# Layer 2's coarse filters made and split four row pairs at a time, and copied into place beside the products

## The edit

The 17 row pairs are made in five sets, four of four pairs (every second coarse row, so that the pairs of a set are neighbouring slices of the padded map `YE`) on 128 partitions, and a lone one of one pair. A set's high part is copied from PSUM by ScalarE, the rest is subtracted by VectorE, the middle part is a copy by ScalarE, and the low part a subtraction by VectorE (sets 0 and 1) or GpSimd (the others). They lie in `thirds`, in the space of the third chunk of layer 3's weights `WP`, so that this chunk's load is issued later, after tile 8's stack. From there copies of 32 x 576 values take the parts to `WT`: column 0 by ScalarE (high) and VectorE (middle, low) before the first tile, and columns 1 to 8 by ScalarE, six copies each, before and between the tiles; TensorE waits at each odd tile for its column. The lone set is made beside the first tiles.

```diff
...
-    NAP = S2 + 1
     GROUPS = TapGroups((2, 2, 2, 2, 1))
     NS = 8
-    NW = 4
     LAG = 5
-    CUT = ((0, 5), (5, TAPS))
+    HALF = TAPS * C // 2
     T = R[:, 0:HR, :]
     XY = R[:, C:2 * C, :]
     G, WT, U, YE, tok, ident, gsum = image
...
         def sem(name):
             return named("d_" + name)
-        REST = R[0:32, HR:HR + NW * TAPS * C // W, :].rearrange("p a b -> p (a b)").rearrange("p (n t c) -> p n t c", n=NW, t=TAPS)
-        MID = sb("MID", [32, NW, TAPS, C], BF16)
+        SETS = ((0, 4), (8, 4), (1, 4), (9, 4), (16, 1))
+        NSET = len(SETS)
+        LONE = NSET - 1
+        thirds = WP[:, CHP * 2:CHP * 3, :].rearrange("p n c -> p (n c)").bitcast(BF16)
+        rests = R[:, HR:HR + LONE * 2 * HALF // W, :].rearrange("p a b -> p (a b)")
+        lone_thirds = sb("lone_thirds", [32, 3 * 2 * HALF], BF16)
+        lone_rest = sb("lone_rest", [32, 2 * HALF])
         st = sb("st", [128, 16])
         ones = sb("ones", [C, 128])
         spread = sb("spread", [C, 2, C])
...
         hi_ready = sem("hi_ready")
         rest_ready = sem("rest_ready")
         mid_ready = sem("mid_ready")
-        mid_stacked = sem("mid_stacked")
-        low_ready = sem("low_ready")
+        low_by_dve = sem("low_by_dve")
+        low_by_pool = sem("low_by_pool")
+        first_high = sem("first_high")
+        first_rest = sem("first_rest")
+        stacked = sem("stacked")
         fil_done = sem("fil_done")
         prod_ready = sem("prod_ready")
         prod_used = sem("prod_used")
...
         def bank(m):
             return P[:, m, :].rearrange("p (r w) -> p r w", r=TR)
-        def halves(a):
-            return [h for h in range(2) if h * 8 <= a <= h * 8 + 8]
-        def filters(a, u):
-            n0, n1 = CUT[u]
-            return P[0:32, (2 * a + u) % 4, 0:(n1 - n0) * C].rearrange("p (t c) -> p t c", c=C)
+        def wide(i):
+            return slice(0, 32 * SETS[i][1])
+        def filters(i):
+            b = 2 * min(i, 3)
+            return P[wide(i), b:b + 2, 0:HALF]
+        def rest(i):
+            flat = lone_rest[:, :] if i == LONE else rests[:, 2 * HALF * i:2 * HALF * (i + 1)]
+            return flat.rearrange("p (u n) -> p u n", u=2)
+        def third(i, m):
+            flat = lone_thirds if i == LONE else thirds
+            at = 2 * HALF * ((0 if i == LONE else 3 * i) + m)
+            return flat[:, at:at + 2 * HALF].rearrange("p (u n) -> p u n", u=2)
+        def stack(copy, j, h, m):
+            a = j + 8 * h
+            i = [n for n, (first, rows) in enumerate(SETS) if a in range(first, first + 2 * rows, 2)][0]
+            at = 32 * ((a - SETS[i][0]) // 2)
+            return copy(WT[32 * m:32 * m + 32, j, :, h, :],
+                        third(i, m)[at:at + 32].rearrange("p u n -> p (u n)").rearrange("p (t c) -> p t c", c=C))
         @block.sync
         def _(sp):
-            for t, src in ahead:
+            for t, src in ahead[:-1]:
                 sp.dma_start(t, src).then_inc(ahead_loaded, 16)
+            sp.wait_ge(mid_ready, LONE)
+            sp.wait_ge(low_by_dve, 2)
+            sp.wait_ge(low_by_pool, 2)
             for n in range(NT):
+                if n == 8:
+                    sp.wait_ge(stacked, 8)
+                    sp.dma_start(ahead[-1][0], ahead[-1][1]).then_inc(ahead_loaded, 16)
                 sp.wait_ge(acc_ev, n + 1)
                 for r in range(TR * n, TR * n + TR):
                     for h in range(2):
...
         @block.scalar
         def _(act):
-            def stack(a):
-                act.wait_ge(rest_ready, a + 1)
-                for h in halves(a):
-                    ins = nc.scalar.activation(WT[32:64, a - 8 * h, :, h, :], REST[:, a % NW], ACT.Copy)
-                ins.then_inc(mid_stacked, 1)
+            def high(i):
+                act.wait_ge(wt_done, i + 1)
+                nc.scalar.activation(third(i, 0), filters(i), ACT.Copy).then_inc(hi_ready, 1)
+            def mid(i):
+                act.wait_ge(rest_ready, i + 1)
+                nc.scalar.activation(third(i, 1), rest(i), ACT.Copy).then_inc(mid_ready, 1)
+            def copy(to, src):
+                return nc.scalar.activation(to, src, ACT.Copy)
+            def stack_all(j):
+                act.wait_ge(hi_ready, NSET if j == 8 else LONE)
+                act.wait_ge(mid_ready, NSET if j == 8 else LONE)
+                act.wait_ge(low_by_dve, 2)
+                act.wait_ge(low_by_pool, 3 if j == 8 else 2)
+                for h in range(2):
+                    for m in range(3):
+                        ins = stack(copy, j, h, m)
+                ins.then_inc(stacked, 1)
             def square(n):
...
                 nc.scalar.activation(bank(6), tile(T, n), ACT.Square, bias=st[:, 11:12], accum_out=sqt[:, n:n + 1]
                                      ).then_inc(tile_squares, 1)
-            for a in range(NAP):
-                act.wait_ge(wt_done, a + 1)
-                for h in halves(a):
-                    for u, (n0, n1) in enumerate(CUT):
-                        ins = nc.scalar.activation(WT[0:32, a - 8 * h, n0:n1, h, :], filters(a, u), ACT.Copy)
-                ins.then_inc(hi_ready, 1)
-                if a >= 1:
-                    stack(a - 1)
-            stack(NAP - 1)
+            high(0)
+            high(1)
+            mid(0)
+            act.wait_ge(hi_ready, 2)
+            for h in range(2):
+                stack(copy, 0, h, 0).then_inc(first_high, 1)
+            mid(1)
+            for i in (2, 3):
+                high(i)
+            for i in (2, 3):
+                mid(i)
+            stack_all(1)
+            high(LONE)
+            stack_all(2)
+            mid(LONE)
             for n in range(NT):
                 square(n)
+                if n + 3 <= 8:
+                    stack_all(n + 3)
             act.wait_ge(vare_ready, 1)
             nc.scalar.activation(st[:, 4:5], st[:, 3:4], ACT.Sqrt).then_inc(std_ready, 1)
         @block.tensor
         def _(pe):
-            for a in range(NAP):
-                if a >= 2:
-                    gate(pe, rest_ready, a - 1, passed)
-                for u, (n0, n1) in enumerate(CUT):
-                    mm = nc.tensor.matmul(P[0:32, (2 * a + u) % 4, 0:(n1 - n0) * C], YE[:, a:a + 2, :].rearrange("p a w -> p (a w)"),
-                                          tok[:, n0 * C:n1 * C], start=True, stop=True)
+            def tokens(i):
+                first, rows = SETS[i]
+                for u in range(2):
+                    mm = nc.tensor.matmul(filters(i)[:, u], YE[:, first:first + 2 * rows, :].rearrange("p a w -> p (a w)"),
+                                          tok[:, HALF * u:HALF * u + HALF], start=True, stop=True)
                 mm.then_inc(wt_done, 1)
-            gate(pe, mid_stacked, NAP, passed)
-            gate(pe, low_ready, NAP, passed)
+            for i in range(LONE):
+                tokens(i)
+            gate(pe, first_high, 2, passed)
+            gate(pe, first_rest, 4, passed)
             for s in range(NT * TAPS + LAG):
                 if s < NT * TAPS:
                     n, t = s // TAPS, s % TAPS
                     if s >= 4:
                         gate(pe, prod_ready, s - 3, passed)
+                    if t == 0 and n % 2:
+                        gate(pe, stacked, (n + 1) // 2, passed)
+                    if s == LAG - 1:
+                        gate(pe, rest_ready, LONE, passed)
+                        tokens(LONE)
                     nc.tensor.matmul(P[:, s % 4, :], WT[:, (n + 1) // 2, t].rearrange("p h c -> p (h c)"), U[:, n % 2, :],
                                      start=True, stop=True).then_inc(fil_done, 1)
                 n, t = (s - LAG) // TAPS, (s - LAG) % TAPS
...
         @block.gpsimd
         def _(pool):
             nc.gpsimd.memset(ones[:, :], 1.0).then_inc(ones_ready, 1)
-            for a in range(NAP):
-                gate(pool, mid_ready, a + 1, passed)
-                for h in halves(a):
-                    ins = nc.gpsimd.tensor_tensor(WT[64:96, a - 8 * h, :, h, :], REST[:, a % NW], MID[:, a % NW], ALU.subtract)
-                ins.then_inc(low_ready, 1)
+            def low(i):
+                gate(pool, mid_ready, i + 1, passed)
+                nc.gpsimd.tensor_tensor(third(i, 2), rest(i), third(i, 1), ALU.subtract).then_inc(low_by_pool, 1)
+            low(2)
+            low(3)
             for s in range(NT * TAPS):
                 n, t = s // TAPS, s % TAPS
+                if s == 3 * TAPS:
+                    low(LONE)
                 f = n * TAPS + GROUPS.first(t)
                 if s == f:
                     continue
...
         def _(dve):
             v = nc.vector
-            for a in range(NAP):
-                dve.wait_ge(hi_ready, a + 1)
-                if a >= NW:
-                    dve.wait_ge(mid_stacked, a - NW + 1)
-                    dve.wait_ge(low_ready, a - NW + 1)
-                h = halves(a)[0]
```

(24 more changed lines are left out.)

## The program it belongs to

```python
def _L2_conv_ref(x, ...):
    y = _avgpool(x, 4)                       # 32 x 32
    y = _block(y, blk1_w1, ...)
    y = _maxpool(y, 2)                       # 16 x 16
    y = _block(y, blk2_w1, ...)
    wt = _conv(y, tok_w, tok_b)              # 1x1, 64 -> 64 * 9 coarse filters
    wt = jax.image.resize(wt, (n, ck2, hs * 8, ws * 8), method='bilinear')
    return _dyn_conv(x, wt, 3)

def _dyn_conv(x, wt, k):
    ...
    for dh in range(k):
        for dw in range(k):
            out = out + xp[:, :, dh:dh + h, dw:dw + w] * wr[:, :, dh * k + dw]
    return out
```

## Baseline

| what | value |
|---|---|
| median of 3 runs | 1006.62 us (1006.21 to 1008.98) |
| profiled execution | 1005.82 us, span of its slowest core 1004.0 us |
| granted clock of the eight cores | 0.916 to 0.922 |
| PE, DVE, ACT, POOL busy, whole span | 81%, 67%, 37%, 36% |
| stretch 716.4 to 748.6 us: PE, DVE, ACT, POOL busy | 20.57, 26.17, 24.51, 24.44 us of 32.20 |
| stretch 748.6 to 760.0 us: granted clock | 0.87 |

### One profiled run, no edit

How to read it: one execution, slowest core, us unless ns; L and a number is a source line. 1 busy time by engine, 2 the same in 40 slices (tenths; PEclk the granted TensorE clock), 3 DMA queues, 4 the chain that set the end, 5 groups by cost and what they waited for, 6 DMA issues and landing times. The chain is left out here.

```text
span 1004.0 us, 12590 instructions; the slowest of 8 cores (998.1 to 1004.0 us)
## 1 busy us (share of the span) xinstructions
PE 814.7 (81%) x4436; PEld 614.9 (61%) x4442; DVE 676.0 (67%) x1069; ACT 374.3 (37%) x586; POOL 358.4 (36%) x256
## 2 busy tenths in 40 slices
PE   0488898999784889999997854787659999599995
PEld 0376798999743668787775632334414443499982
DVE  2788639559246878899988537301589998299616
ACT  2488835761048944432332111000361111288000
POOL 0000000000000027888886554600288886284005
PEclk9999899899976999999998876899999999799788
DMA  9000000000262000000000004800341111300005
GB/s 186 1 1 1 1 1 1 1 1 1 50 150 64 1 1 0 1 1 1 1 1 1 1 1 58 108 1 0 111 158 29 43 42 44 118 1 2 2 1 168
DMA packets 38751, 33.97 MB, mean 34 GB/s; under 512 B 18753, under 2 KB 36385, under 8 KB 37058
## 3 DMA queue, kind: packets, MB, share of 16 engines
q1 hardware_dynamic: 36914, 32.69, 13.6%
q10 hardware_dynamic: 1776, 0.47, 0.3%
HBM read 24.76 MB, written 4.19 MB: 29 GB/s over the span
## 5 line engine op out<-in xcount | busy, mean ns | idle before, releaser
L1150 POOL TENSOR_TENSOR b_ACC<-b_ACC,b_PROD 128x1016 f32<-128x1016 f32 (+3 forms) x69 | 154.4, 2238 | 418.9 <-DVE b_PROD L1284 408.8
L321 ACT ACTIVATE a_D<-a_LINE,a_COORD 128x512 f32<-128x512 f32 x192 | 119.0, 709 | 49.1 <-PE a_P L389 32.0
L1118 PE MATMUL b_P<-b_G,b_W3P 128*128 128x512 f32 (+1 forms) x300 | 97.4, 407 | 13.7 <-DVE b_PROD L1284 7.9
L543 DVE TENSOR_SCALAR a_D<-a_D 128x1024 f32<-128x1024 f32 x96 | 66.6, 694 | 56.1 <-ACT a_D L321 56.1
L389 PEld LDWEIGHTS a_P<-a_D 128*128 128x128 f32 x768 | 90.7, 194 | 18.9 <-DVE a_D L543 15.3
L389 PE MATMUL a_P<-a_D 128*128 128x128 f32 x768 | 95.6, 281 | 6.5 <-DVE a_D L543 5.2
L406 PE MATMUL a_P<-lines,a_XT 128*128 128x128 f32 x768 | 90.5, 283 | 11.3 <-DVE lines L549 11.3
L406 PEld LDWEIGHTS a_P<-lines,a_XT 128*128 128x128 f32 x768 | 90.0, 200 | 12.4 <-issue 12.4
L1764 DVE TENSOR_TENSOR WP<-d_P,g_G 128x512 f32<-128x512 f32 x144 | 90.6, 684 | 4.3 <-DMA lines<-in_x_dram 3.1
L1727 POOL TENSOR_TENSOR WP<-WP 128x512 f32<-128x512 f32 x64 | 80.6, 1271 | 19.9 <-DVE WP L1764 19.1
L1700 PE MATMUL d_P<-WP,ident 128*128 128x512 f32 x160 | 81.8, 595 | 0.6 <-POOL WP L1727 0.5
(11 more groups left out here) (318 smaller groups left out, 1389.2 us busy)
## 6 DMA issues: line engine op xcount, KB each, us to landing
WP<-in_w_pairs_dram SPq DMA_DIRECT2D x4, 2080.0 KB, 13.2
a_D<-in_x_dram SPq DMA_DIRECT2D x8, 512.0 KB, 14.2
lines<-in_x_dram SPq DMA_DIRECT2D x8, 512.0 KB, 14.7
lines<-lines SPq DMA_DIRECT2D x128, 32.0 KB, 3.4
out_dram<-lines SPq DMA_DIRECT2D x4, 1024.0 KB, 5.5
WP<-in_blocks_dram SPq DMA_DIRECT2D x12, 288.0 KB, 7.1
a_XT<-in_interp_dram SPq DMA_DIRECT2D x1, 768.0 KB, 8.1
b_ACC<-in_w_dram SPq DMA_DIRECT2D x1, 576.0 KB, 5.9
```

The costliest lines, as they stand in the source:

```text
L321: ins = nc.scalar.activation(D[:, g % UN, m].rearrange("p r w -> p (r w)"), LINE[:, m].rearrange("p r w -> p (r w)"), ACT.Abs, bias=COORD[ ...
L543: v.tensor_scalar(flat(g), flat(g), 1.0, 1.0, ALU.min, ALU.subtract).then_inc(tents_ready, 1)
L1118: mm = nc.tensor.matmul(P[:, 2 + 2 * (s % 2) + u, 0:m * W], W3P[:, w, t, :], (G, GL)[g][:, r0 + TR * u:r0 + TR * u + m, 1:1 + W], start=i ...
L1150: nc.gpsimd.tensor_tensor(acc(p)[:, rr, cc], acc(p)[:, rr, cc], part, ALU.add).then_inc(added, 1)
```

## Timing with the edit

Faster: a run takes 1.8% less time than it did.

The kernel after is faster: 0.9819 of the time before, 95% interval 0.980 to 0.9838, which is 18.2 us of 1006.62 us (16.3 to 20.1). Its profiled run took 988.63 us, the span of its slowest core was 986.8 us.

What follows compares the result with a forecast made beforehand. VectorE and TensorE, over 99% busy, bound the tiles, which can only begin earlier. A 22.1 us earlier start, less 1.8 stall and 1.1 for the lone row, nets 19.2: 1006.6 - 19.2 = 987.4 us, range 984.5 to 991.

Steps and rivals of the forecast that it cites:

- Four row pairs for the price of one: In layer 2's filter making: instruction time goes by elements per partition, so four rows cost what one did.
- The first product 22 us earlier: At the start of layer 2's apply part: first product at about 727.2 us, not 749.3; 22 us gained.
- a chain of token products, ScalarE's copies and VectorE's subtractions and copies: Before the tiles: from 716.5 us, token products to 719.5, ScalarE to 723.1, VectorE to 725.4, then two 0.8 us subtractions.
- 2.9 us given back: In the tiles: 1.8 us of stall at tile 1 and 1.1 us for the lone row, off the gain.
- a wait for the second tile's column of `WT`: At tile 1: its stack lasts to about 734 us, nine products till 733; 1.5 to 2 us of stall with latencies.
- 1.1 us on the lone set: In the tiles: the lone row costs VectorE 0.8 us and TensorE a few tenths.
- The copies beside the tiles are free: In the tiles: later stacks, 4.1 us for two tiles of 6.4 us each, hide on ScalarE, 14% busy there.
- A lower clock of TensorE: In the tiles: after about 3 us idle, TensorE gets the lower clock; 25 us of it ends at 1012 us; slower 0.02.
- The forecast of 19.2 us: Whole kernel: net gain 22.1 - 1.8 - 1.1 = 19.2 us, from 1006.6 to 987.4 us.

## Review

### Why the prediction was right

**The main cause.** The kernel gained 18.2 us (ratio 0.9819, interval 0.980 to 0.9838) because the tiles, which TensorE and VectorE fill, begin 22.7 us earlier: VectorE's first product stands 10.3 us behind the start of layer 2's apply part in place of 33.0 (means of eight cores). Both halves of the change are needed. With wide making alone, and all copies into `WT` ahead of the tiles, the kernel took 1023.7 us when ScalarE made them all (1.0148 of before), and 0.9974 of before (0.9944 to 1.0004) with the copies shared between ScalarE and VectorE. With the overlap alone, and narrow sets of one row pair as before, it took 1.0022 of before (0.9988 to 1.0056): the first product came at 12.4 us, but the tiles took 123.3 us in place of 101.9 on the same core. Wide making shrinks the work of VectorE, TensorE and GpSimd, which have little or no room beside the tiles; what it adds, 50 copies of 0.68 us, goes to ScalarE, which had been busy for only 2.75 of 20 us beside the tiles.

**Four row pairs for the price of one: right.** The prediction said that an instruction's time goes by its elements per partition, so that a set of four pairs on 128 partitions costs what one pair on 32 did. ScalarE's copy of 576 elements took 679 ns on 128 partitions and 681 on 32; GpSimd's subtraction 1274 ns on 128 and 1273 on 32; VectorE's 755 and 736. For weight loads the Trainium skill, page "TensorE: Matmul & The Clock Gate", section "LDWEIGHTS (loading the stationary operand)", says that 32 x 128 takes as long as 128 x 128; no run here shows that pair, since what changed in the token products' weights was the columns, from 32 to 128.

**The first product 22 us earlier: right, 22.7 measured.** The prediction took the new start as a chain of token products, ScalarE's copies and VectorE's subtractions and copies. The chain came out near its sum: the second copy of a high part began 3.4 us after the first token product, the last of VectorE's four copies ended at 8.8 us, where 8.9 was forecast (1.64 us for the four, 1.2 to 1.6 expected), and two subtractions followed in 1.42 us. VectorE's copies ran at 0.41 us each here with GpSimd idle. The VectorE casts of the kernel before took 0.45 us while GpSimd was idle and 0.58 to 1.28 us beside its subtractions, mean 0.79; between 722 and 735 us each cast ended 0.3 us behind the end of the subtraction inside which it had begun, while the later ones, beside ten subtractions without a gap, took 0.68 or 0.69 us. By the Trainium skill, page "SBUF — State Buffer", section "SBUF: two separate sides", VectorE in a mode with two ports and GpSimd share a pair of ports that is locked for a whole instruction; the trace agrees for the casts up to 735 us, and does not show such a wait in the later ones. The new order has no such cast.

**2.9 us given back: about the right size, with a cause that the prediction had only in part.** The tiles' stretch grew by 2.0 us as a mean (102.5 to 104.5) and by 2.6 us from the slowest core before to the slowest after (101.9 to 104.5). Four of the cores before, none of them the slowest, took 102.9 to 103.1 us: their granted clock was 0.50 in the first 4 us of the tiles, where the slowest had 0.50 for 2 us. The prediction put up to 1.8 us on a wait for the second tile's column of `WT` and 1.1 us on the lone set. In the tiles VectorE waited 2.4 us for filter products (0.4 before), 1.18 of it on the slowest core behind its fourth product and 0.79 at the second tile, and the lone subtraction took 0.74 us. The first of these waits the prediction did not have. It stands behind the lone token products, but it does not go away with them: with them moved from filter product 4 to 12 the stretch became 106.4 to 106.7 us, 2 us longer. TensorE waits there for GpSimd's first sum, which stands behind two subtractions of 1.27 us that the change put there; the first identity matmul starts 4.15 us behind VectorE's first product in place of 2.8, and the lone products had filled that wait. The prediction had counted those subtractions only toward the second tile's column. What they cost by themselves no run shows.

**The copies beside the tiles are free: right.** With each of the 36 copies of columns 3 to 8 made twice, the tiles' stretch stayed at 104.5 us. Laying out a column takes 4.15 us of ScalarE and goes with each of the first six tiles, not with every second tile as the prediction said; with a square of 0.9 us that is 5.0 of 6.2 us, so the margin is smaller than it was given.

**A lower clock of TensorE: it came, but for 3 to 4 us and not 25.** The strongest way to a slower kernel was that TensorE, idle before the tiles, is granted 1.2 GHz for some 25 us of them. On the slowest core after, the granted clock was 0.73, 0.50, 0.91 and 1.00 in the first four stretches of 2 us of the tiles, and 1.00 from there on. The kernel before had such a beginning too, 0.50, 0.95 and 1.00 on its slowest core, and so had the kernel with all copies ahead of the tiles, where TensorE had been idle for 35.8 us and the clock was 0.50 for the first 4 us; its tiles took 102.6 us. What the clock costs at the start of the tiles is thus paid in each of these kernels, and what it adds after lies within the 2.0 us above.

**The sum.** 22.7 - 2.0 = 20.7 us. On the profiled cores 1.1 us was lost ahead of the change, in code that it doesn't touch, and 0.7 us behind it, which makes 18.9 us of mean span. The forecast of 19.2 us (987.4 us) stands beside 18.2 us measured, or 988.4 us. That the two are so close is in part luck: what the prediction dealt with came to 1.5 us more than it said, and the 1.8 us outside of it, which it had at nothing, took that back. Where these come from was not tried; the start of the part differs by 9 to 10.5 us between the cores of one run, in both kernels.

### What to carry to other kernels

If preparatory work on few partitions stands ahead of a stage that fills its engines, look for two things together: a way to do it on all partitions, and an idle engine for the relayout that this brings. Either alone gave nothing to speak of here: narrow work beside full engines came back at full price (the tiles took 21 us more, for a start 20 us earlier), and wide work with its relayout ahead of the stage cost what it saved, or more. In the overlap, look at the start: see what stands ahead of the first result that the full engines wait for (here GpSimd's first sum behind two new subtractions, which moved TensorE's first identity matmul from 2.8 to 4.15 us).

### What the runs showed that was not expected

- SyncE's queue is close to a bound of its own. It issues 8 transposes for each tile of 6.2 us, and when it was behind it needed 45.2 us for 64 of them, 0.71 us each, which is 5.7 us for a tile. With the copies beside the tiles made twice, one wait ahead of a load held it 10 us longer; on that core the transposes behind it ended 8 us later, layer 3 started 20.4 us behind the last sum's start and not 11.5, and the kernel took 992.3 us or more where it had taken 988.6, with nothing changed in the products.
- Taking work out of TensorE's first microseconds in the tiles made them slower: with the lone set's matmuls moved to a later place TensorE idled 1.50 us, its granted clock was 0.69 and not 0.96 in the next 5 us, and the tiles took 2 us longer. Which of these cost how much was not separated.
